# A fused patch-attention and local-attention block: reordering the first part, before the attention loop

## The diff under test

The tables are scaled only when all of the input is normalised; spans 2 and 3 are normalised before the patch steps; the halves of the projection weights are rounded in patch steps 0 and 1 (before: 2 and 3), the four input spans in steps 2 to 5 (before: 3 to 6). Pool's list becomes: cosine table, weight split, sine table, input splits 0 and 1, masks, input splits 2 and 3 (before: in attention steps 1 and 3), split of the first layer's w1; the second layer's w1 is split between the sum and the scaling of tile 0's rotated queries and keys. The squares of tile 0 go behind the last patch step on ScalarE, those of tile 1 behind the copies of tile 0's queries and keys. The floor of the squared norms becomes a maximum over pairs, the second of each pair preset to the floor.

```diff
--- before.py
+++ after.py
@@ -255,7 +255,8 @@
         xs = x1
         work = sb("work", [P, 6 * INNER])
         rot1, rot2, sq = (work[:, 2 * INNER * i:2 * INNER * (i + 1)] for i in range(3))
-        ss = sb("ss", [P, 2 * HEADS])
+        ss_pair = sb("ss_pair", [P, 2 * HEADS, 2])
+        ss = ss_pair[:, :, 0]
         ssc = sb("ssc", [P, 2 * HEADS])
         lnss = sb("lnss", [P, 2 * HEADS])
         rnorm = sb("rnorm", [P, 2 * HEADS])
@@ -444,7 +445,7 @@
                 sp.dma_start(xs[64:P, g * WIDE:(g + 1) * WIDE],
                              xin[64:P, g * WIDE:(g + 1) * WIDE]).then_inc(xs_in[g], 16)
 
-            sp.wait_ge(zeroed, 8)
+            sp.wait_ge(zeroed, 9)
             shift_input(0)
             shift_input(1)
             sp.dma_start(wo_s[:], wo.rearrange("l (c p) n -> p l c n", p=P)).then_inc(w_in, 16)
@@ -513,6 +514,7 @@
             pool.memset(h_lo[:, 0:1].bitcast(F32), 0.0).then_inc(zeroed, 1)
             pool.memset(v_tok[1][:], 0.0).then_inc(zeroed, 1)
             pool.memset(k_t[0][:], 0.0).then_inc(zeroed, 1)
+            pool.memset(ss_pair[:, :, 1], NORM_FLOOR_SQ).then_inc(zeroed, 1)
             pool.memset(eps_s[:, 0:1], LN_EPS).then_inc(zeroed, 1)
             pool.memset(eps_s[:, 1:2], LN_UNSHIFT).then_inc(zeroed, 1)
 
@@ -540,8 +542,8 @@
             repeat_patches(1)
             repeat_patches(2)
 
-            pool.wait_ge(scale_in, 32)
-            for table, table_in in ((cos_w, cos_in), (sin_w, sin_in)):
+            def scale_table(table, table_in):
+
                 pool.wait_ge(table_in, 16)
                 for part in range(2):
                     pool.tensor_tensor(table[:, :, part, :], table[:, :, part, :],
@@ -560,19 +562,27 @@
                 span = slice(g * WIDE, (g + 1) * WIDE)
                 pool.tensor_tensor(h_lo[:, span], xs[:, span], h_hi[:, span], ALU.subtract).then_inc(h_split, 1)
 
-            split_wqkv(0)
-            split_first(0)
-            pool.wait_ge(masks_in, 16)
-            pool.tensor_copy(masks[:], masks_f).then_inc(masks_done, 1)
-            split_first(1)
-            pool.wait_ge(w1_in, 16)
-            for other in range(LAYERS):
+            def split_w1(other):
+
                 pool.tensor_copy(w1_hi[:, other, :], w1_raw[:, other, :]).then_inc(w1_split, 1)
                 pool.wait_ge(w1_split, 2 * other + 1)
                 pool.tensor_tensor(w1_lo[:, other, :], w1_raw[:, other, :], w1_hi[:, other, :],
                                    ALU.subtract).then_inc(w1_split, 1)
-            pool.wait_ge(w1_split, 2 * LAYERS)
-            pool.wait_ge(h_split, 2)
+
+            pool.wait_ge(scale_in, 32)
+            pool.wait_ge(xn_done, TILES)
+            scale_table(cos_w, cos_in)
+            split_wqkv(0)
+            scale_table(sin_w, sin_in)
+            split_first(0)
+            split_first(1)
+            pool.wait_ge(masks_in, 16)
+            pool.tensor_copy(masks[:], masks_f).then_inc(masks_done, 1)
+            split_first(2)
+            split_first(3)
+            pool.wait_ge(w1_in, 16)
+            split_w1(0)
+            pool.wait_ge(h_split, SPANS)
             pool.wait_ge(wqkv_split, 1)
             pool.wait_ge(tables_done, 4)
             pool.wait_ge(masks_done, 1)
@@ -620,6 +630,9 @@
                     n = t + n0
                     if there(t + 1) and (layer == 0 or t >= 0):
                         sum_rotated(n + 1)
+                        if n == -1:
+                            split_w1(1)
+                            pool.wait_ge(w1_split, 2 * LAYERS)
                         scale_rotated(n + 1)
                     if there(t):
                         for g in range(2):
@@ -629,10 +642,6 @@
                         pool.wait_ge(probs_n_done, 2 * n + 2)
                         split_input(layer, SPANS - 1)
                         pool.wait_ge(h_split, split_before(TILES * (layer + 1)))
-                    if layer == 0 and t in (1, 3):
-                        split_first(2 + t // 2)
-                        pool.wait_ge(h_split, 3 + t // 2)
-
                 if layer > 0:
                     pool.wait_ge(tables_done, 4 * (layer + 1))
                     for g in range(SPANS - 2):
@@ -951,7 +960,7 @@
             act.dma_start(small[:], small_d).then_inc(const_in, 16)
             act.dma_start(a_wqkv_s[:], a_wqkv_t).then_inc(aw_in, 16)
             act.preload_act_table_set("natural_log_exp_and_others")
-            act.wait_ge(zeroed, 8)
+            act.wait_ge(zeroed, 9)
 
             def input_rstd(g):
 
@@ -1007,11 +1016,12 @@
                     take_patch_qk(1)
                 if t in (2, 3):
                     take_input(t)
-                    if t == 2:
+                if t in (0, 1):
+                    if t == 0:
                         act.wait_ge(wqkv_in[0], 16)
-                    round_part(0, (t - 2) * W_PART)
-                if 3 <= t < 3 + SPANS:
-                    round_first(t - 3)
+                    round_part(0, t * W_PART)
+                if t in (2, 3, 4, 5):
+                    round_first(t - 2)
 
             def norms(n):
                 after(act, qk_ready, n + 1)
@@ -1033,15 +1043,13 @@
                     take_input(0)
                     input_rstd(1)
                     take_patch_qk(0)
-                    take_input(1)
                     input_rstd(2)
                     input_rstd(3)
-                if t == A_STEPS:
-                    norms(0)
+                    take_input(1)
 
             over_patches(act, patch_step, in_front)
+            norms(0)
             inverse_norms(0)
-            norms(1)
 
             for layer in range(LAYERS):
                 def take_v(n, parity):
@@ -1114,7 +1122,7 @@
                         take_k(n + 1, 1 - parity)
                         if is_at(t, TILES - 2):
                             clear_passed(1 - parity)
-                    if there(t + 2) and not is_at(t, -1):
+                    if there(t + 2) and (layer == 0 or t >= 0):
                         norms(n + 2)
                     if there(t - 1):
                         take_o(n - 1)
@@ -1216,15 +1224,13 @@
                     patch_out(t - 2)
                 if there(t, A_STEPS):
                     patch_values(t)
-                if t in (0, 1):
-                    normalize_input(t + 2)
 
             def sum_squares(n):
                 after(dve, sq_done, n + 1)
-                dve.reduce_sum(ss[:], sq[:].rearrange("p (h d) -> p h d", d=DH), AX.X).then_inc(ss_done, 1)
+                dve.reduce_sum(ss, sq[:].rearrange("p (h d) -> p h d", d=DH), AX.X).then_inc(ss_done, 1)
                 after(dve, ss_done, 2 * n + 1)
                 after(dve, lnss_done, n)
-                dve.tensor_scalar(ssc[:], ss[:], NORM_FLOOR_SQ, None, ALU.max).then_inc(ss_done, 1)
+                dve.tensor_reduce(ssc[:], ss_pair[:], AX.X, ALU.max).then_inc(ss_done, 1)
 
             def rotate(n, t, table):
 
@@ -1257,8 +1263,11 @@
                     normalize_input(1)
                     input_stats(2)
                     input_stats(3)
+                    normalize_input(2)
+                    normalize_input(3)
                     dve.wait_ge(const_in, 16)
                     dve.wait_ge(a_ones_done, 2)
+                    dve.wait_ge(zeroed, 9)
 
             over_patches(dve, patch_step, in_front)
             dve.wait_ge(tables_done, 4)
@@ -1270,7 +1279,6 @@
             rotate(1, 1, cos_w)
             rotate(1, 1, sin_w)
             put_patches(1)
-            sum_squares(1)
 
             for layer in range(LAYERS):
                 def maxima(n, g):
```

## The program it belongs to

```python
xn = _layernorm(x)                       # 2048 tokens x 128
x  = x + _L0_attn_ref(xn, ...) + _L0_ffn_ref(xn, ...)

# _L0_attn_ref ("patches"): groups of 20 tokens, every second one, 16 heads of 8;
# only the first 13 blocks of 40 tokens are attended
dots = einsum('brhsd,brhtd->brhst', q, k) * scale
out  = einsum('brhst,brhtd->brhsd', softmax(dots), v)      # then @ Wout.T + bout

# _L0_ffn_ref: two layers, 8 heads of 64, window of 64
h = shift_token(x);  q, k, v = split(h @ wqkv)
q = l2norm(q) * qs;  k = l2norm(k) * ksc                   # norm clipped at 1e-12
q, k = rotary_xpos(q, k)
x = x + local_attention(q, k, v) @ wo
h = layernorm(shift_token(x)) * lg + lb
a, g = split(h @ w1 + b1);  x = x + (a * gelu(g)) @ w2 + b2
```

## Where the time went without the edit

| | |
|---|---|
| time, median of 3 (lowest to highest) | 406.12 us (405.74 to 406.98) |
| profiled execution: time, span | 406.56 us, 404.8 us |
| busy, of the span | TensorE 87%, ScalarE 71%, VectorE 69%, Pool 63% |
| 0 to 43 us (input and patches) | TensorE busy 24.9 us, VectorE 29.3 us |
| 43 to 65 us (last patch, first tiles) | TensorE busy 14.8 us, VectorE 12.7 us |
| 115 to 165 us (attention loop) | TensorE busy 49.7 us, Pool 43.7 us |
| granted TensorE clock | 0.76 in 15 to 30 us, 0.88 to 43, 0.72 to 55, 0.83 to 65, 1.00 in the loop |

### Its profile

The page is one execution under the profiler, slowest core; times in us unless marked ns, Lnnn a source line. Parts: engine busy times, 40 slices in busy tenths (PEclk is TensorE's granted clock), DMA queues, the critical chain, the costliest instruction groups (busy, mean ns, idle before and its releaser), DMA issues. The chain is left out here.

```text
span 404.8 us, 10584 instructions
## 1 busy us (share of the span) xinstructions
PE 353.8 (87%) x3911; PEld 270.3 (67%) x3943; DVE 280.8 (69%) x478; ACT 288.7 (71%) x878; POOL 255.3 (63%) x236
## 2 busy tenths in 40 slices
PE   1748578999999999987799677999999999988995
PEld 1636456887888888755456355888888888755562
DVE  3876657788877877647768556877877877465363
ACT  2625238988999999974374687898998898874630
POOL 2656766998998888833025569888888888520000
PEclk9968869999999999998999989999999999999999
DMA  6953231223223222210500012322222222200001
GB/s 212 352 110 104 80 117 40 48 61 72 54 60 75 55 59 67 62 33 8 215 0 2 0 39 53 73 54 62 61 65 62 68 59 60 62 15 6 26 26 53
DMA packets 35298, 27.63 MB, mean 68 GB/s; under 512 B 19077, under 2 KB 29231, under 8 KB 34735
## 3 DMA queue, kind: packets, MB, share of 16 engines
q1 hardware_dynamic: 34959, 26.49, 24.9%
q10 hardware_dynamic: 288, 0.46, 0.4%
HBM read 9.64 MB, written 1.05 MB: 26 GB/s over the span
## 5 line engine op out<-in xcount | busy, mean ns | idle before, releaser
L1073 ACT ACTIVATE probs<-ps,neg_max 128x128 f32<-128x128 f32 x256 | 89.8, 377 | 6.9 <-DVE neg_max L1278 5.9
L598 POOL TENSOR_TENSOR qkn<-work 128x512 f32<-128x512 f32 x64 | 80.5, 1280 | 10.3 <-PE ps L790 3.8
L606 POOL TENSOR_TENSOR qkn<-qkn,rnorm 128x512 f32<-128x512 f32 x64 | 65.4, 1043 | 25.7 <-ACT rnorm L1027 25.7
L612 POOL TENSOR_TENSOR probs_n<-probs,row_inv 128x512 f32<-128x512 f32 x64 | 66.5, 1040 | 20.3 <-DVE row_inv L1283 17.7
L1073 ACT ACTIVATION_READ_ACCUMULATOR probs<-ps,neg_max 128x1 f32 x256 | 55.4, 216 | 0.0
L1020 ACT ACTIVATE work<-ps 128x1024 f32<-128x1024 f32 x32 | 32.8, 1025 | 25.7 <-DVE work L1234 15.3
L1278 DVE TENSOR_REDUCE neg_max<-ps 128x4 f32<-128x512 f32 x64 | 41.0, 681 | 9.9 <-PE ps L806 9.9
L187 PE MATMUL ps<-wqkv_hi,h_hi 128*128 128x512 f32 x96 | 43.1, 449 | 0.0
L1234 DVE TENSOR_TENSOR work<-ps,cos_w 128x1024 f32<-128x1024 f32 x32 | 39.0, 1220 | 2.9 <-PE ps L189 2.3
L1224 DVE TENSOR_REDUCE ss<-work 128x16 f32<-128x1024 f32 x32 | 38.8, 1212 | 3.1 <-ACT work L1020 2.8
L820 PE MATMUL ps<-small,probs_n 128*128 128x128 f32 x256 | 35.8, 280 | 4.8 <-POOL probs_n L612 2.7
(11 more groups left out here) (127 smaller groups left out, 736.2 us busy)
## 6 DMA issues: line engine op xcount, KB each, us to landing
v_off<-v_tok SPq DMA_DIRECT2D x64, 128.0 KB, 2.3
k_t<-k_t SPq DMA_DIRECT2D x30, 128.0 KB, 2.2
cos_w<-in_cos_t SPq DMA_DIRECT2D x2, 1024.0 KB, 7.4
sin_w<-in_sin_t SPq DMA_DIRECT2D x2, 1024.0 KB, 9.4
x_shift<-x SPq DMA_DIRECT2D x64, 32.0 KB, 1.8
x_raw<-in_x SPq DMA_DIRECT2D x4, 256.0 KB, 4.5
x<-xin SPq DMA_DIRECT2D x8, 128.0 KB, 5.3
out<-o_t SPq DMA_DIRECT2D x4, 256.0 KB, 2.3
```

What stands on the lines that cost most here:

```text
L598: pool.tensor_tensor(to, first, second[:, :, ::-1, :], ALU.add).then_inc(rot_summed, 1)
L606: pool.tensor_tensor(of, of, rnorm[:, part * HEADS:(part + 1) * HEADS].unsqueeze(2) .broadcast_to([P, HEADS, DH]), ALU.mult).then_inc(rot_ ...
L612: pool.tensor_tensor(probs_n[:, 4 * g:4 * g + 4, :], probs[:, 4 * g:4 * g + 4, :], row_inv[:, 4 * g:4 * g + 4].unsqueeze(2).broadcast_to([ ...
L1073: e = act.activation(probs[:, k, :], s_ps[g][:, cw * P:(cw + 1) * P], ACT.Exp, bias=neg_max[:, k:k + 1], accum_out=row_sum[:, k:k + 1])
```

## Expected

TensorE was taken as nearly always busy in the attention loops, with the first 60 us' largest hole on VectorE. 5.8 + 0.8 + 1.0 + 1.0 = 8.6 us off 406.1 us gave 397.5 us, 394 to 402 us in 8 cases of 10.

## Measured

New time over old: 0.9891, so faster.

| | before | after |
|---|---|---|
| time, median of 4 (lowest to highest) | 406.21 us (405.74 to 406.98) | 401.97 us (400.93 to 402.55) |
| ratio, 95% interval | | 0.9891 (0.9864 to 0.9918) |
| span of the profiled execution | 404.8 us | 400.8 us |

A forecast was written before the change was run, and what follows sets the result against it.

The forecast's parts named there:

- The first term: Patch steps: VectorE's normalisation of the third span is held up by Pool's table work; Pool's waiting removes 5.8 us.
- The orders behind the patches: Between patches and tile 0's scores: 0.8 us from the last copy, 1.0 us from tile 1's squares, w1 split about free.
- the last patch copy: Behind the patches, the copy of the last probabilities stood behind tile 0's squares; about 0.8 us comes back.
- the squares of tile 1: They now follow the copies of tile 0's queries and keys, for which the scores wait: 1.0 us gained.
- the split of w1: Second split, 1.63 us and its cast, stands where Pool idled 2.31 us before scaling tile 0: costs about nothing.
- The two input splits out of the loop: Two Pool splits of 1.28 us leave the attention loop; with TensorE busy beside them, 1.0 us for both.

## Afterwards

### Why the prediction was right in its direction and twice too large

**The main cause is that Pool's table scaling no longer runs beside VectorE's normalisation.** The prediction read 5.8 us out of four normalisations that took 7.46 us beside Pool's table work and 1.65 us later, and put them down to Pool. That mechanism was right, though the 1.65 us were read as free of Pool and were not: Pool's sine table ran until 25.50 us, and the first of those four took 0.88 us until 25.58 us. With one added line in the old kernel, a wait of Pool for the normalisations, the same four took 1.14 us and the later four 1.10 us, and the kernel went from 406.08 to 402.57 us (ratio 0.9873, 0.9810 to 0.9937), which is most of what the whole change brought (4.2 and 5.6 us in two measurements). With the normalisations put back into the patch steps and the wait taken out, all other reorderings kept, they took 3.69 and 8.88 us and the kernel 409.58 us, against 400.76 us for the change and 406.36 us for the kernel before. The rest of the change without this part is thus a loss: Pool's denser list catches both normalisations.

The stretched operations subtract and multiply between SBUF tiles. VectorE's maxima of the patch steps, which read PSUM, took 0.49 us at 18.41 us in the kernel after, beside Pool's table work, and 0.47 to 0.49 us in every other step. The small floor operation tells the same: as a VectorE TENSOR_SCALAR it took 174 to 1277 ns in the kernel before, as a TENSOR_REDUCE over pairs 186 to 188 ns in the kernel after, in all 32 cases:

```profile
L1227 DVE TENSOR_SCALAR ssc<-ss x32: 174/175/1277, 50.7 to 345.0; 128x16 f32<-128x16 f32 x32
```

```profile
L1233 DVE TENSOR_REDUCE ssc<-ss_pair x32: 186/186/188, 45.7 to 341.0; 128x16 f32<-128x32 f32 x32
```

(The three numbers are minimum, median and maximum in ns.) The longest old one lay inside one Pool instruction and ended with it, as if it had waited for the whole of it, while a new one in the middle of such an instruction took its usual time. Kernel before, then kernel after:

```profile
90.34 1.28 POOL L598 TENSOR_TENSOR qkn<-work 128x512 f32<-128x512 f32 x1
90.38 1.28 DVE L1227 TENSOR_SCALAR ssc<-ss 128x16 f32<-128x16 f32 x1
```

```profile
227.75 1.26 POOL L608 TENSOR_TENSOR qkn<-work 128x512 f32<-128x512 f32 x1
227.87 0.19 DVE L1233 TENSOR_REDUCE ssc<-ss_pair 128x16 f32<-128x32 f32 x1
```

17 of the 32 old ones started in the last 0.02 us of a Pool instruction, so their median is low. The Trainium skill, page "SBUF — State Buffer", section "Who interferes with whom", says that the two engines hold a pair of SBUF ports exclusively for whole instructions, that tensor_scalar can need it and tensor_reduce doesn't on trn2. The rows above agree; who held what isn't in a trace, so the ports themselves stay the page's.

**The first term was mis-sized: 5.8 us forecast for the patches, 4.3 us found at the seventh patch step (40.44 to 36.11 us; 36.69 us in a second trace).** The step of the reasoning that failed is that whatever leaves VectorE leaves the path. VectorE's normalisations did shrink by 6.3 us, even more than the 5.8 us. But once the stall was gone, VectorE waited 2.50 us for the third step's scores, and TensorE had waited 1.85 us for ScalarE before them, which was copying the second chunk of patch keys; before, this copy lay under the stall. At the second step 4.8 us were won (23.19 to 18.41 us), since both spans' normalisations, 2.79 us, now stand ahead of it, at the third 3.8 us (26.27 to 22.52 us). TensorE, ScalarE and VectorE of the kernel after:

```profile
20.10 0.61 PE L724 MATMUL ps<-small,probs_t 128*80 128x128 f32 x4 [1.85 <-ACT work L1002]
...
18.34 1.61 ACT L1002 ACTIVATE work<-ps,small 128x272 f32<-128x272 f32 x4
...
19.82 0.85 ACT L992 CAST wqkv_hi<-x_shift 128x768 fp32r<-128x768 f32 x1
...
22.52 0.49 DVE L1197 TENSOR_REDUCE a_max<-ps 128x16 f32<-128x320 f32 x1 [2.50 <-PE ps L712]
```

Between 20 and 25 us ScalarE was busy 4.35 us (0.47 us before), also with rounding the weights. The rounding is not seen to cost anything there: its halves ended at 20.67 and 22.41 us, each before the transposes for which ScalarE's copy waited (20.71 and 22.92 us). That the copy on ScalarE is what holds the steps is read from the waits; it wasn't tried by itself.

**The orders behind the patches were right in sum, but not for the reason given.** Forecast were 0.8 us for the last patch copy, 1.0 us for the squares of tile 1 and nothing for the split of w1. From the end of tile 0's second rotation to its scores the stretch shrank from 10.9 us (46.62 to 57.48 us) to 8.8 us (43.31 to 52.15 us), 2.0 us. The term of the last patch copy was too small: with the copy ahead of the squares, the scale factors of tile 0 were ready 3.2 us behind the rotation (46.49 us) instead of 4.9 us (51.50 us), and the projection of tile 1, which stood behind that copy on TensorE, no longer held up the transposes. The squares of tile 1 were sized rightly: from the first transposes to the scores it took 2.6 us (49.58 to 52.15 us) instead of 3.5 us (53.96 to 57.48 us). The split was the error: the wait that it was to fill was gone, and it held the scaling until 48.48 us. With the split moved ahead of tile 0's sum, where Pool idled 4.11 us, the scores came at 49.89 us instead of 52.15 or 51.47 us, 6.9 us behind the end of the rotation (42.95 us). So the orders without the split were worth 3.9 us here, not 1.8 us, and the split took 1.6 to 2.3 us of it. A wait seen in the old trace was taken as free room in a new order that removes the cause of the wait. The total of that kernel, 401.06 us, doesn't show the gain.

**The two input splits out of the loop were sized rightly.** From tile 0's scores to the scaling of tile 15 the first layer took 110.6 us before and 109.6 us after, 1.1 us less, against 1.0 us forecast. The other traces without these splits in the loop took 109.3 us, and the kernel before with the wait, which kept them there, 111.0 us. They were not moved by themselves, so part of this can be the clock or the other orders.

**The rest went to TensorE's clock, which the prediction left out.** In the first trace the six matmuls of tile 0's projection behind the patches took 2.7 us instead of 1.7 us, and layer 2 gave 2.2 us back at its start. The largest piece there is one group of twelve matmuls: 5.1 us instead of 3.6 us, with matmuls of 0.63 us in place of 0.40 us, though the idle time ahead of them was the same 2.9 us. The levels are those of 1.2 and 2.4 GHz (granted clock near 0.5 and 1.0). In a second trace of the same kernel the clock fell only 1.5 us into the group, and it took 5.3 us; that trace gave 1.6 us back, and over the two measurements of the change the gain came out as 4.2 and 5.6 us. The Trainium skill, page "TensorE: Matmul & The Clock Gate", section "Part 1: The HAM clock gate", says that the activity watch behind the clock runs on its own and isn't reset by a kernel's start; the two traces of one kernel, with the clock at other moments, agree. All six traces with the change's order in layer 2 (the change twice, shifted twice, with the split moved, with the normalisations back) had the group at 5.1 to 5.3 us, and from the scaling of tile 15 of layer 1 to that of tile 3 of layer 2 they took 87.1 to 89.6 us; the two traces with the old order had 3.6 us each, and 86.3 and 86.5 us. The earlier start alone is no reason: the old order with the wait reached the group 2.4 us earlier than without it and lost nothing, and the change shifted by 5.8 us reached it at 226.9 us, 1.0 us later than the kernel before, and lost 1.7 us all the same. Six against two speak for a loss that comes with the new order; what in it does so, or whether two traces are too few, stays open.

In short, of 8.6 us forecast 6.4 us were there when the first layer ended, and 4.2 us at the end.

### What to carry to other kernels

When one operation of VectorE shows several times the duration of its twin elsewhere, look at what Pool runs at that moment: one wait that keeps them apart took 3.5 us off this kernel, and a denser Pool list with the two side by side made it 3.2 us slower. A wait seen in a trace is room only as long as the change leaves its cause in place; work out the new arrival of both sides before something is put into it. Where TensorE idles for some us at the start of a stage, its clock can come out otherwise in the next execution or the next order, here worth 1 to 2 us a stage, so read the gain from landmarks ahead of such stages as well as from the total.

### What the hardware showed that was not expected

- Twice TensorE stood still in the middle of a group of matmuls for which the trace shows no wait: 2.37 us between the sixth and seventh of eight in the kernel before with the wait added, and 0.75 us at the same spot in the first trace of the change. A gap of 2.02 us inside four transposes appeared in the kernel with the normalisations put back, and one of 0.23 us at the like spot in the change. The DMA share was 0.90 in the first 1.3 us of the longest gap (from 23.7 us) and 0.30 in the rest of it, 0.69 in the one of 0.75 us and 0.26 in the one of 2.02 us, so full queues don't stand beside all of them. What TensorE waited for wasn't tested.
- The same program spread over 404.4 to 409.9 us in 19 executions of the kernel before. Such a spread within one kernel is larger than most terms of the sum.
